# The next picture in eight transfers over eight slots in place of three in one slot

**Trace summary.** One profiled execution on the slowest core, in us unless ns is written; L12 is line 12 of the kernel. 1 busy time (PEld: TensorE's weight loads), 2 busy tenths in 40 slices (PEclk: granted clock), 3 DMA queues, 4 the chain that ended last, 5 costly groups with the idle time before them and its releaser, 6 DMA issues.

```text
span 13842.0 us, 261382 instructions
## 1 busy us (share of the span) xinstructions
PE 11880.0 (86%) x71396; PEld 9385.8 (68%) x71396; DVE 10423.1 (75%) x39940; ACT 7363.9 (53%) x17030; POOL 10207.0 (74%) x9220
## 2 busy tenths in 40 slices
PE   4888888888888888888888888888888888888888
PEld 3666666666776666666666766666666666666676
DVE  7777777777777787777777777777777777777782
ACT  2555555555555555555555555555555555555554
POOL 1777777777777777777777777777777777777776
PEclk6999999998999999999998999999999999999999
DMA  2555555555555555555555555555555555555554
GB/s 73 152 138 150 149 141 148 143 147 151 139 146 147 143 150 145 147 148 139 149 154 136 148 146 145 149 139 147 153 137 150 149 142 148 142 144 153 138 146 121
DMA packets 1643020, 1983.96 MB, mean 143 GB/s; under 512 B 527807, under 2 KB 1129023, under 8 KB 1628991
## 3 DMA queue, kind: packets, MB, share of 16 engines
q1 hardware_dynamic: 1346366, 1359.69, 35.1%
q0 software_dynamic: 294912, 604.57, 17.2%
HBM read 1898.00 MB, written 65.01 MB: 142 GB/s over the span
## 4 chain that ended last, share of the span: by engine, by line
PE 37%; DVE 34%; issue 11%; DMA 11%; POOL 3%; SPq 2%; ACT 2%; DVEq 0%; ACTq 0%; POOLq 0%
DMA moving<-keyspace 9%; PE bank L987 8%; PE bank L1028 5%; PE bank L869 4%; DVE apart L1697 3%; POOL gath L797 3%; DVE row_f L1700 3%; DVE decay L1572 3%; PE bank L1002 3%; PE bank L1015 3%; DVE onehot L1799 2%; PE bank L973 2%; PE bank L950 1%; DVE best_i L1610 1%; DVE wide L1555 1%
## 5 line engine op out<-in xcount | busy, mean ns | idle before, releaser
L797 POOL DMA_INDIRECT gath<-in_table_dram,rowsT x9216 | 10206.8, 1108 | 3604.7 <-issue 2638.9
L1252 ACT ACTIVATE weight<-bank 128x512 f32<-128x512 f32 x3584 | 2138.3, 597 | 4835.8 <-PE bank L1002 4807.7
L987 PE MATMUL bank<-weight,rowtab 128*128 128x256 f32 x12288 | 3472.4, 408 | 0.0
L987 PEld LDWEIGHTS bank<-weight,rowtab 128*128 128x128 f32 x12288 | 2521.7, 206 | 619.9 <-issue 81.7
L1028 PEld LDWEIGHTS bank<-spread,gath 128*128 128x128 f32 x18432 | 2495.2, 199 | 419.3 <-DMA gath<-in_table_dram,rowsT 284.0
L1028 PE MATMUL bank<-spread,gath 128*128 128x96 f32 x18432 | 2472.0, 279 | 231.8 <-DMA gath<-in_table_dram,rowsT 231.6
L1245 ACT ACTIVATE bank<-bank,seventeen 128x512 f32<-128x512 f32 x3584 | 2369.3, 661 | 13.9 <-PE bank L1002 10.9
L1002 PE MATMUL bank<-moving,pick_b 96*128 96x512 bf16 x3584 | 1450.8, 405 | 541.0 <-DMA moving<-keyspace 540.8
L1015 PE MATMUL bank<-moving,pick_b 96*128 96x512 bf16 x3584 | 1464.1, 409 | 287.0 <-ACT bank L1245 219.8
L1821 DVE TENSOR_REDUCE negmax<-bank 128x1 f32<-128x128 f32 x512 | 146.0, 285 | 1536.3 <-PE bank L1002 1525.6
L1564 DVE TENSOR_TENSOR_SCAN decay<-decay,wide 128x1024 f32<-128x1024 f32 x512 | 1169.2, 2284 | 26.3
(11 more groups left out here) (268 smaller groups left out, 19162.5 us busy)
## 6 DMA issues: line engine op xcount, KB each, us to landing
rowtab<-in_tableD_dram SPq DMA_DIRECT2D x2048, 256.0 KB
wide<-states SPq DMA_DIRECT2D x512, 512.0 KB, 5.5
moving<-keyspace SPq DMA_DIRECT2D x3072, 64.0 KB
gath<-in_table_dram,rowsT POOLq DMA_INDIRECT x9216
moving<-keyspace SPq DMA_DIRECT2D x3072, 32.0 KB
pix<-in_x_dram SPq DMA_DIRECT2D x64, 1024.0 KB
pix<-in_x_dram SPq DMA_DIRECT2D x128, 512.0 KB
keyspace<-split SPq DMA_DIRECT2D x192, 256.0 KB, 2.1
```

The source lines that it names most:

```text
L797: pool.indirect_dma_start(out=gath[:, u % RING, j, :], out_offset=None, in_=table, in_offset=bass.IndirectOffsetOnAxis(ap=rowsT[k][:, col: ...
L987: mm(dense_ps[:, 0:TOK], rowtab[:, r, s % 2 * 2 + half, :], weight[s % 2][:, half * TOK:(half + 1) * TOK], start=(s % 16 == 0 and half == ...
L1252: ins = af(weight[s % 2][:], zd_ps[s % 2][:], ACT.Exp, scale=-1.0)
```

**Old kernel.**

| what | before |
|---|---|
| median time | 13866.05 us (13849.43 to 13900.89) |
| the profiled execution's own time | 13843.79 us |
| its span in the trace | 13842.0 us |
| PE busy | 11880.0 us (86%) |
| DVE busy | 10423.1 us (75%) |
| POOL busy | 10207.0 us (74%) |
| ACT busy | 7363.9 us (53%) |
| moved by DMA | 1983.96 MB, mean 143 GB/s |
| chain: DMA moving<-keyspace | 9% of the span |
| granted TensorE clock, mean | 0.914 |

**Computes.**

```python
h = _L0_tok_ref(x, ...)                        # reads the picture: means and keys/values of its pixels
h = h + _L0_attn_ref(_layernorm(h), ...)       # selective scan, forward and backward
h = h + _L0_ffn_ref(_layernorm(h), ...)
# in _L0_ffn_ref:
q = (x @ Wq).reshape(b, n, HEADS, DIM) * DIM ** (-0.5)
kv_scores, indices = _pk(x, Wq_pk, pk_keys)    # top 16 of 4096 rows for each of 8 heads
k = jnp.einsum('bnhk,bnhkd->bnhd', kv_scores, keys_table[ind])
v = jnp.einsum('bnhk,bnhkd->bnhd', kv_scores, values_table[ind])
```

**Modification.** The three transfers of the picture (1 MB and twice 512 KB) in slot 13 become eight of 256 KB, one in each of the slots 13, 15, ... 27, each behind the key tile of its slot. The first four fill partitions 0 to 63, the last four partitions 64 to 127. The waits for the old picture stand before the first alone. The readers wait for 128 instead of 48, as eight transfers count 16 each.

```diff
-13 x+3 m16+0
+13 m16+0 x0+3
 14 t9+0 m17+0
-15 m18+0
+15 m18+0 x1+3
 16 t10+0 m19+0
-17 out-1 m20+0
+17 out-1 m20+0 x2+3
...
-27 m30+0
+27 m30+0 x7+3
...
-            def load_image(a):
-
-                wait(sp, kv_ready, a * NKV)
-                wait(sp, pixels_summed, a)
-                sp.dma_start(pix[0:C, :], x[a]).then_inc(x_loaded, 16)
-                sp.dma_start(pix[C:P, 0:HALFPIX], x[a][:, HALFPIX:]).then_inc(x_loaded, 16)
-                sp.dma_start(pix[C:P, HALFPIX:], x[a][:, 0:HALFPIX]).then_inc(x_loaded, 16)
+            def load_image(a, q):
+
+                if q == 0:
+                    wait(sp, kv_ready, a * NKV)
+                    wait(sp, pixels_summed, a)
+                part, other = slice(q % 4 * EIGHTH, (q % 4 + 1) * EIGHTH), slice((q + 2) % 4 * EIGHTH, ((q + 2) % 4 + 1) * EIGHTH)
+                if q < 4:
+                    sp.dma_start(pix[0:C, part], x[a][:, part]).then_inc(x_loaded, 16)
+                else:
+                    sp.dma_start(pix[C:P, part], x[a][:, other]).then_inc(x_loaded, 16)
...
-                        wait(act, x_loaded, a * 48)
+                        wait(act, x_loaded, a * 128)
```

More of the change, by code:

```diff
@@ L31 @@
 HALFPIX = N // 2 * TOK
+EIGHTH = HALFPIX // 2
 UNITS = PK_HEADS * TILES
@@ L268 @@
 12 t8+0 m15+0
-13 x+3 m16+0
+13 m16+0 x0+3
 14 t9+0 m17+0
-15 m18+0
+15 m18+0 x1+3
 16 t10+0 m19+0
-17 out-1 m20+0
+17 out-1 m20+0 x2+3
 18 t11+0 m21+0
-19 m22+0
+19 m22+0 x3+3
 20 t12+0 m23+0
-21 m24+0
+21 m24+0 x4+3
 22 t13+0 m25+0
-23 m26+0
+23 m26+0 x5+3
 24 t14+0 m27+0
-25 m28+0
+25 m28+0 x6+3
 26 t15+0 m29+0
-27 m30+0
+27 m30+0 x7+3
 28 t16+0 m31+0
@@ L757, in period @@
                         store_split(a, ka, int(name[2]))
-                    elif name == "x":
+                    elif name[0] == "x":
                         if not isinstance(a, int) or a > 0:
-                            load_image(a)
+                            load_image(a, int(name[1]))
                     elif name == "out":
@@ L1450, in first @@
                 if name == "ps":
-                    wait(dve, x_loaded, a * 48)
+                    wait(dve, x_loaded, a * 128)
                     wait(dve, scores_moved, a * 4 - 4)
```

**Outcome.** Faster: a run takes 3.6% less time than it did.

With the picture in eight transfers the kernel takes 13362.18 us (median of 4 runs, 13349.94 to 13370.74) against 13857.74 us before (4 runs, 13837.5 to 13900.89; the first three of them have the median of 13866.05). The ratio is 0.9638, 95% interval 0.9613 to 0.9663: 495.6 us less, or 7.87 us for each of the 63 pictures loaded in the loop. It lies in the range forecast, 22 us above the point.

A forecast was written before the change was run, and what follows sets the result against it. It took a DMA backlog to bound the kernel where the change acts: about 11 us per image gained, capped by GpSimd at 10.1, less 1.5, stated as 8.4 for 63 pictures, gives 13340 us; range 13220 to 13560 in 8 cases of 10.

The forecast's parts named there:

- The picture's backlog: Slot 13: 2 MB sent ahead of the key tiles stops TensorE 6.78 us; cut into pieces, the stop goes, 6.8 us per image.
- The half clock behind the stop: After TensorE's stop about 9 us of work runs at half clock; most of that goes, some 4 us.
- VectorE's work moves up with it: The rest of the image's work moves up too, as VectorE also waits for TensorE during the stop; no separate size given.
- GpSimd caps the gain: GpSimd's 144 gathers per image wait only 10.1 us for TensorE in 209 us, so an image takes at least 199 us.
- Pieces behind which key tiles and gathers land later: Key tiles and gathers that now land behind the pieces take back about 1.5 us per picture.
- The sum: 8.4 us for each of 63 pictures, about 530 us off 13866 us: 13336 us, or 13340.
- The other side: Pieces in eight slots each delay a key tile 1.5 us: 12 us per image back against 11 gained, 13930 us; slower 0.03.

**Why the prediction was right, and where its terms were off.**

The main cause of the 496 us: 2 MB of picture stood in SyncE's queue in slot 13 ahead of the key tiles, and TensorE stopped once per picture until they had drained. Spreading the picture over slots took TensorE's wait for key tiles from 540.8 to 70.6 us. It was the spreading: three large transfers over slots 13, 19 and 23 gave 13354 us, while all eight pieces in slot 13 left a stop of 6.80 us and gave 13782 us. What held the gain at 496 us was GpSimd: with a fourth of the gathers left out in both kernels the same change gave 646 us (that edit also takes away a fourth of the gathers' traffic; the two weren't separated).

The prediction's points, one by one:

- *The picture's backlog stops TensorE for 6.8 us per image, and spreading ends it.* Right. The matmul that waited 6.78 us waits for nothing now, and over the launch 7.5 us per picture are gone (470 us over 63). The Trainium skill, in "DMA: Bandwidth & Descriptors", section "Queues, rings and completion order", says that on each DMA engine one issuer's descriptors are consumed in ring order, and that the engine takes turns between the queues. The runs agree: cutting the picture into pieces in the same slot left the stop (6.80 us), while in 8 us in which those pieces drained (6059 to 6067) GpSimd's gathers, in a queue of their own, still moved 0.20 of the 1.61 MB.
- *The half clock behind the stop costs some 4 us more.* Right in kind, and shown in size only where GpSimd doesn't hold things up: with a fourth of the gathers left out, TensorE's matmuls took 239 us less after the change, 3.8 us per picture. With all gathers they took 161 us less, 2.6 us per picture. Part was lost again as TensorE now waits for gathers elsewhere (202 waits in place of 120) and the clock falls there too: four product matmuls took 1.91 us again ahead of a wait of 2.64 us for a gather. The Trainium skill, in "TensorE: Matmul & The Clock Gate", section "What's actually happening", says that the throttled state is the default and activity lifts it; the traces agree, with a clock of 0.50 after a stop of 6.8 us and 1.00 when the stop is gone.
- *VectorE's work moves up with it.* Right: VectorE is busy for 10423.1 us before and 10428.1 us after, in a span 489 us shorter.
- *GpSimd caps the gain at 10.1 us per picture, as an image can't take less than 199 us.* The cap is real (without a fourth of the gathers the change is worth 646 us), but this term was mis-sized. Over the launch GpSimd's gathers and the gaps between them take (10215.6 + 2673.7) / 64 = 201.4 us per image, and most of the 172.4 us still put down to TensorE are gaps of the usual 0.3 us (451 waits), another 2 us per image. So its pace is some 203.5 us, and before the change its real waits, 703.8 us less 0.3 us for each of 634, were 514 us, 8.0 us per image. The one image that was read ahead of the prediction says the same: its 10.1 us were seven waits, and without 0.3 us for each they are 8.0 us. The prediction took the usual gap between two gathers as slack; its 199 us are lower still than the pace of the launch because that image took 209 us where the mean is some 211.5 (203.5 + 8.0). After the change 37 us of real waits are left in the launch, by the same count (172.4 less 0.3 us for each of 451).
- *Pieces behind which key tiles and gathers land later cost 1.5 us per picture.* Mis-sized: with 12 KB loaded in place of each 2 MB picture the kernel takes 13339 us, 23 us less than with the pieces, 0.4 us per picture. The pieces delay next to nothing that TensorE waits for: its waits for key tiles are 74.4 us there and 70.6 us with the pieces.
- *The sum, 8.4 us per picture and 13340 us.* It came to 7.87 us and 13362 us. (The sum's own terms, 10.1 less 1.5, make 8.6 us and not 8.4.) The cap taken 2 us too wide and the cost of the pieces taken 1 us too high offset each other, so the close hit is part luck: the two causes are right, their two sizes are not.
- *The other side, 1.5 us of delay in each of eight slots and 13930 us,* did not come: all waits for key tiles together are 70.6 us over the launch, where 1.5 us in eight slots of 63 pictures would be 756 us.

**What to carry to other kernels.**

A large prefetch that isn't urgent should not stand in one place in the queue that feeds the inner loop: compare the time that it takes to drain (15.5 us here with what shared the engines) with the lead of the small tile behind it (three slots, some 8 us: asked for at 6042.79 and wanted at 6050.65 in one run). Spread it over slots; the size of the pieces matters little as long as each drains within that lead (1 MB did, in 6.9 us). Before adding up what ended waits will give, work out how much the next serial engine really waits, without its usual gap between two instructions: here GpSimd had 8.0 us per image to give, and that was about the gain (7.87), though the stop and the slow clock were worth 10.3 with fewer gathers.

**What the runs showed of the hardware that wasn't expected.**

- Putting the picture behind one key tile moved the stop by one slot and didn't shorten it (7.08 us): the next tile had a table tile of 256 KB ahead of it in the queue besides, and landed 17.7 us after the picture's first issue instead of 15.5.
- GpSimd's gathers don't all take the same time. The timeline of GpSimd in the changed kernel, in the stretch 6163 to 6183, where VectorE is busy for 19.62 of 20 us and the DMA share is 0.70:

```profile
6161.16 1.96 POOL L801 DMA_INDIRECT gath<-in_table_dram,rowsT  x1 [0.30 <-issue]
6163.43 0.95 POOL L801 DMA_INDIRECT gath<-in_table_dram,rowsT  x1 [0.30 <-issue]
6164.68 2.54 POOL L801 DMA_INDIRECT gath<-in_table_dram,rowsT  x1 [0.30 <-PE bank L1006]
```

And TensorE's, shortly after:

```profile
6177.65 1.91 PE L991 MATMUL bank<-weight,rowtab 128*128 128x256 f32 x4
6182.21 1.44 PE L1032 MATMUL bank<-spread,gath 128*128 128x96 f32 x8 [2.64 <-DMA gath<-in_table_dram,rowsT]
```

A gather takes 0.95 us there or up to 2.54, 12 are made in 20 us, and TensorE waits 2.64 us for one, at the lower clock (1.91 us for four product matmuls). In 6223 to 6243, with VectorE busy for 18.79 us and a DMA share of 0.46, 16 gathers take 15.43 us together. So VectorE's busy share alone doesn't explain it; whether the kind of VectorE's work or the load on the DMA engines does wasn't tried.
